# One token group's scores and exponentials placed ahead of the previous group's value product

**Trace summary.** One profiled execution on the slowest core, in us unless ns is written; L12 is line 12 of the kernel. 1 busy time (PEld: TensorE's weight loads), 2 busy tenths in 40 slices (PEclk: granted clock), 3 DMA queues, 4 the chain that ended last, 5 costly groups with the idle time before them and its releaser, 6 DMA issues.

```text
span 322.1 us, 8425 instructions
## 1 busy us (share of the span) xinstructions
PE 269.3 (84%) x3090; PEld 237.7 (74%) x3090; DVE 209.9 (65%) x565; ACT 150.5 (47%) x270; POOL 178.1 (55%) x160
## 2 busy tenths in 40 slices
PE   7879877900569999999999999999999999999420
PEld 2658656500339889999899998999899999999310
DVE  2646997679879886969697976465565646464200
ACT  1356864586325575747464742434334342424000
POOL 4522642022148786878788785657566665655120
PEclk9999989655599999999999999999999999999975
DMA  7999999515221767878777877878787877875117
GB/s 227 367 334 386 373 392 386 201 65 228 81 70 45 263 187 253 236 235 249 236 245 203 276 203 233 255 235 249 207 273 201 268 217 253 240 245 117 24 18 260
DMA packets 31848, 72.77 MB, mean 226 GB/s; under 512 B 4407, under 2 KB 18269, under 8 KB 31421
## 3 DMA queue, kind: packets, MB, share of 16 engines
q10 hardware_dynamic: 11117, 40.43, 32.2%
q0 software_dynamic: 8512, 9.99, 19.2%
q1 hardware_dynamic: 12176, 21.76, 19.2%
HBM read 27.06 MB, written 11.55 MB: 120 GB/s over the span
## 4 chain that ended last, share of the span: by engine, by line
PE 69%; DVE 15%; DMA 6%; issue 3%; ACT 2%; POOL 1%; SPq 1%; DVEq 0%; POOLq 0%; ACTq 0%
PE ps L1040 11%; PE ps L1042 10%; PE ps L1041 10%; PE ps L1057 9%; PE ps L1058 9%; PE ps L1059 9%; PE ps L1023 3%; DVE stats L626 3%; DMA z_rows<-arena 2%; DVE arena L775 2%; DMA xs<-in_x 2%; DVE xs L668 2%; PE ps L931 2%; DVE w L620 1%; PE ps L904 1%
## 5 line engine op out<-in xcount | busy, mean ns | idle before, releaser
L1040 PE MATMUL ps<-arena,xs 128*128 128x128 f16 x544 | 92.8, 219 | 1.5 <-issue 1.5
L1041 PE MATMUL ps<-arena,xs 128*128 128x128 f16 x544 | 92.9, 219 | 0.0
L1042 PE MATMUL ps<-arena,xs 128*128 128x128 f16 x544 | 92.9, 219 | 0.0
L577 ACT ACTIVATE ps<-ps 128x512 f32<-128x512 f32 x74 | 43.1, 582 | 99.8 <-PE ps L1042 96.0
L398 POOL DMA_INDIRECT z_rows<-arena x37 | 59.9, 1619 | 46.8 <-DVE arena L831 44.4
L1057 PE MATMUL ps<-w,arena 128*128 x296 | 81.3, 275 | 3.1 <-issue 3.1
L838 DVE SCALAR_TENSOR_TENSOR arena<-ps,arena 128x512 f16<-128x512 f32 x74 | 47.6, 686 | 53.7 <-ACT arena L583 53.7
L1059 PE MATMUL ps<-w,arena 128*128 x296 | 81.4, 275 | 1.0 <-issue 1.0
L1058 PE MATMUL ps<-w,arena 128*128 x296 | 81.3, 275 | 0.0
L380 POOL DMA_INDIRECT slot_w<-w_rows,arena x37 | 50.0, 1350 | 13.2 <-issue 11.0
L1040 PEld LDWEIGHTS ps<-arena,xs 128*128 128x128 f16 x544 | 53.2, 98 | 2.5 <-issue 2.5
(11 more groups left out here) (181 smaller groups left out, 340.5 us busy)
## 6 DMA issues: line engine op xcount, KB each, us to landing
xs<-w ACTq DMA_DIRECT2D x68, 512.0 KB
w<-in_L_ffn_W SPq DMA_DIRECT2D x16, 1024.0 KB, 13.8
xs<-in_x SPq DMA_DIRECT2D x4, 512.0 KB, 8.0
u_rows<-arena ACTq DMA_DIRECT2D x4, 512.0 KB, 5.7
z_rows<-xs ACTq DMA_DIRECT2D x1, 2048.0 KB, 6.3
out<-z_rows SPq DMA_DIRECT2D x2, 1024.0 KB, 7.0
arena<-u_rows,arena POOLq DMA_INDIRECT x39
slot_w<-w_rows,arena POOLq DMA_INDIRECT x37
```

The source lines that it names most:

```text
L577: act.activation(ps[:, 2 + half], ps[:, half], ACT.Silu, scale=1.0 / (W_SCALE * X_SCALE)).then_inc(silu_done, 1)
L1040: pe.matmul(o, hi[:, part], xh[:, s, k], start=(k == 0), stop=False)
L1041: pe.matmul(o, hi[:, part], xl[:, s, k], start=False, stop=False)
L1042: ins = pe.matmul(o, lo[:, part], xh[:, s, k], start=False, stop=(k == KD - 1))
```

**Timings so far.**

| | us |
|---|---|
| median of 3 runs | 328.66 |
| profiled execution | 323.85 |
| span of its profile | 322.1 |
| PE, DVE, ACT, POOL busy in the span | 269.3, 209.9, 150.5, 178.1 |
| start of the value adds (L668) of groups 0, 1, 2, 3 | 28.52, 38.75, 49.96, 59.94 |
| start of the scaling of the residual (L731) | 66.16 |
| start of the first counting product (L1003) | 71.36 |

**Reference program.**

```python
def _layernorm(x, axis=-1, eps=1e-05): ...

# attention: Wq, Wk, Wv are 256 x 256
q = query @ Wq + bq
k = key @ Wk + bk
v = value @ Wv + bv
scores = jnp.einsum('bik,bjk->bij', q, k)
A = jax.nn.softmax(BETA * scores, axis=-1)          # BETA = 1/16
return jnp.einsum('bij,bjk->bik', A, v)
...
# experts: E = 8, K = 2, H = 1024
xn = (x - mu) * jax.lax.rsqrt(var + EPS) * gamma + beta
probs = jax.nn.softmax(jnp.einsum('btd,ed->bte', xn, router_w) / TEMP, axis=-1)
w, idx = jax.lax.top_k(probs, K)
wdense = jnp.sum(jax.nn.one_hot(idx, E, dtype=w.dtype) * w[..., None], axis=-2)
h = jax.nn.silu(jnp.einsum('btd,edf->betf', xn, W1))
y = jnp.einsum('betf,efd->betd', h, W2)
return jnp.einsum('bte,betd->btd', wdense, y) + x
...
x = x + jnp.tanh(g_xattn[0]) * _L0_xattn_ref(_layernorm(x), ctx_1024, ctx_1024, ...)
x = x + jnp.tanh(g_ffn[0]) * _L0_ffn_ref(_layernorm(x), ...)
```

**Change tried.** The loops of ScalarE, VectorE and TensorE over the groups are put in another order. The scores alternate between PSUM banks 2 and 6, so that the router's scores of all groups lie in bank 7 and the setup's use of bank 6 moves to banks 4 and 7. The sums of exponentials and the spread of x are kept for two groups. Centring and exponentials of group t + 1 stand ahead of the value add of group t; the choice of a group's experts comes one loop sooner. The conversion of a weight chunk on ScalarE moves from behind the previous group's work to behind the copy of the turned probabilities. The filler products of TensorE (WARM) are moved.

```diff
@@ -53,7 +53,7 @@
 PEELED = len(LATE_LOWER)
 
 
-WARM = [20, 6, 8, 12, 4]
+WARM = [20, 8, 4, 4, 8, 12, 4]
 UNUSED = TOP * B * S
 
 
@@ -165,8 +165,12 @@
         r_bias = sb("r_bias", [P, E])
         vr = sb("vr", [P, B, E])
         vT = setup[:, 1536:1536 + KD * B * C].rearrange("p (k b c) -> p k b c", k=KD, b=B)
-        sd1 = sb("sd1", [P, G])
-        den = sb("den", [P, G])
+        sd1 = sb("sd1", [P, 2, G])
+        den = sb("den", [P, 2, G])
+
+        def score_bank(g):
+            return ps[:, 2 + 4 * (g % 2), 0:G * CX].rearrange("p (i c) -> p i c", i=G)
+
         lg_x = sb("lg_x", [P, 2, G, E])
         gb16 = sb("gb16", [P, KD, 2])
         stats = sb("stats", [P, G, 6])
@@ -501,38 +505,38 @@
                 act.wait_ge(u_made, g + 1)
                 act.dma_start(u_view[:, G * g:G * g + G, :], ub[:, g % 2]).then_inc(u_written[g], 16)
 
-            for n in FILL[0]:
-                upper(n)
+            def exponentials(g):
+                act.wait_ge(centred, g + 1)
+                for i in range(G):
+                    ins = act.activation(pr[:, g % 2, i], score_bank(g)[:, i, 0:C], ACT.Exp, scale=BETA,
+                                         bias=small[:, 0, i:i + 1], accum_out=den[:, g % 2, i:i + 1])
+                ins.then_inc(exped, 1)
+
+            exponentials(0)
+            act.wait_ge(setup_pe, 5)
+            copy(v_sb[0:C], ps[0:C, 3])
+            act.activation(tg[:], ps[:, 5, 400:402], ACT.Tanh).then_inc(gates_made, 1)
+            act.wait_ge(setup_pe, 6)
+            copy(vT, ps[:, 4, 0:KD * B * C].rearrange("p (k b c) -> p k b c", k=KD, b=B))
             for t in range(NG):
-                act.wait_ge(centred, t + 1)
-                for i in range(G):
-                    ins = act.activation(pr[:, t % 2, i], ps[:, 2, i * CX:i * CX + C], ACT.Exp, scale=BETA,
-                                         bias=small[:, 0, i:i + 1], accum_out=den[:, i:i + 1])
-                ins.then_inc(exped, 1)
-                if t == 0:
-                    act.wait_ge(setup_pe, 5)
-                    copy(v_sb[0:C], ps[0:C, 3])
-                    act.activation(tg[:], ps[:, 5, 400:402], ACT.Tanh).then_inc(gates_made, 1)
-                act.wait_ge(p_turned, t + 1)
-                act.activation(pT[0:C], ps[0:C, 3], ACT.Copy).then_inc(pT_made, 1)
                 if t + 1 < NG:
                     turned_x(t + 1)
                 if t == 0:
-                    act.wait_ge(setup_pe, 6)
-                    copy(vT, ps[:, 6, 0:KD * B * C].rearrange("p (k b c) -> p k b c", k=KD, b=B))
                     act.wait_ge(setup_pe, 7)
-                    copy(vr[0:C], ps[0:C, 6, 320:320 + B * E].rearrange("p (b e) -> p b e", b=B))
+                    copy(vr[0:C], ps[0:C, 7, 320:320 + B * E].rearrange("p (b e) -> p b e", b=B))
+                act.wait_ge(p_turned, t + 1)
+                act.activation(pT[0:C], ps[0:C, 3], ACT.Copy).then_inc(pT_made, 1)
+                for n in FILL[t]:
+                    upper(n)
                 if t >= 1:
                     norm_u(t - 1)
-                    if t == 1:
-                        norm_x(3)
-                    for n in FILL[t + 1][:1] if t >= 2 else ():
-                        upper(n)
                     store_u(t - 1)
-                for n in FILL[t + 1][t >= 2:]:
-                    upper(n)
-                if t == 0:
-                    norm_x(2)
+                if t + 1 < NG:
+                    exponentials(t + 1)
+                if t + 2 < NG:
+                    norm_x(t + 2)
+            for n in FILL[NG]:
+                upper(n)
             norm_u(NG - 1)
             store_u(NG - 1)
 
@@ -635,6 +639,10 @@
                 dve.tensor_scalar(x_bias[:, g % 2], mv[:, 0, g % 2, :, 0], -1.0, None, ALU.mult)
                 dve.tensor_scalar(var1[:, g % 2], mv[:, 0, g % 2, :, 1], EPS, None, ALU.add).then_inc(stats1, 1)
 
+            def spread_x(g):
+                dve.wait_ge(pow1, g + 1)
+                link(dve.tensor_tensor(sd1[:, g % 2], var1[:, g % 2], rstd1[:, g % 2], ALU.mult))
+
             def norm_x(g):
 
                 if g == 1:
@@ -648,17 +656,18 @@
             def centre(g):
 
                 dve.wait_ge(scored, g + 1)
-                scores = ps[:, 2, 0:G * CX].rearrange("p (i c) -> p i c", i=G)
-                dve.tensor_tensor(sd1[:], var1[:, g % 2], rstd1[:, g % 2], ALU.mult)
+                scores = score_bank(g)
+                if g >= 2:
+                    spread_x(g)
                 link(dve.tensor_reduce(small[:, 1], scores[:, :, 0:C], AX.X, ALU.max))
-                link(dve.tensor_tensor(lg_x[:, g % 2], scores[:, :, C:CX], sd1[:].unsqueeze(2).to_broadcast([P, G, E]),
+                link(dve.tensor_tensor(lg_x[:, g % 2], scores[:, :, C:CX], sd1[:, g % 2].unsqueeze(2).to_broadcast([P, G, E]),
                                        ALU.mult))
                 dve.tensor_scalar(small[:, 0], small[:, 1], -BETA, None, ALU.mult).then_inc(centred, 1)
 
             def attend(g):
 
                 dve.wait_ge(exped, g + 1)
-                link(dve.reciprocal(small[:, 2], den[:]))
+                link(dve.reciprocal(small[:, 2], den[:, g % 2]))
                 if g == 0:
                     dve.wait_ge(gates_made, 1)
                 link(dve.tensor_scalar(small[:, 3], small[:, 2], tg[:, 0:1], None, ALU.mult))
@@ -675,12 +684,12 @@
                 dve.tensor_scalar(var2[:, 0, g], var, 1.0 + EPS, EPS * EPS, ALU.mult, ALU.add)
                 dve.tensor_scalar(less_mean[:, g], mean, -1.0, None, ALU.mult)
                 dve.tensor_scalar(var2[:, 1, g], var, EPS, None, ALU.add).then_inc(stats2, 1)
+                dve.wait_ge(logits_done, g + 1)
+                dve.tensor_tensor(lg[:], ps[:, 7, 0:G * E].rearrange("p (i e) -> p i e", i=G),
+                                  small[:, 3].unsqueeze(2).to_broadcast([P, G, E]), ALU.mult).then_inc(u_logits_read, 1)
 
             def logits(g):
 
-                dve.wait_ge(logits_done, g + 1)
-                dve.tensor_tensor(lg[:], ps[:, 6 + g % 2, 0:G * E].rearrange("p (i e) -> p i e", i=G),
-                                  small[:, 3].unsqueeze(2).to_broadcast([P, G, E]), ALU.mult).then_inc(u_logits_read, 1)
                 dve.wait_ge(u_logits_read, g + 1)
                 link(dve.tensor_tensor(lg[:], lg[:], lg_x[:, g % 2], ALU.add))
                 dve.wait_ge(pow2, g + 1)
@@ -707,25 +716,27 @@
             variance_x(1)
             norm_x(0)
             norm_x(1)
+            for g in (0, 1):
+                spread_x(g)
             dve.wait_ge(rg_summed, 1)
             for b in range(B):
                 ins = dve.scalar_tensor_tensor(out=gk[:, :, b, C:CX], in0=ps[:, 2, 0:E].unsqueeze(1).to_broadcast([P, KD, E]),
                                                scalar=-1.0 / D, in1=rg[:], op0=ALU.mult, op1=ALU.add)
             ins.then_inc(rg_centred, 1)
+            variance_x(2)
+            centre(0)
             for t in range(NG):
-                centre(t)
-                if t + 2 < NG:
-                    variance_x(t + 2)
+                if t == 1:
+                    variance_x(3)
+                    dve.wait_ge(const_made, N_CONST)
                 for n in FILL[t]:
                     lower(n)
-                if t == 2:
-                    dve.wait_ge(const_made, N_CONST)
-                if t >= 2:
-                    choose(t - 2)
                 if t >= 1:
                     logits(t - 1)
+                    choose(t - 1)
+                if t + 1 < NG:
+                    centre(t + 1)
                 attend(t)
-            choose(NG - 2)
 
             dve.wait_ge(pow3, NG)
             link(dve.tensor_scalar(res_scale[:, 0], rstd2[:, 1], tg[:, 1:2], None, ALU.mult))
@@ -905,15 +916,16 @@
                 ins.then_inc(x_turned, 1)
 
             def score(g):
-                if g >= 1:
-                    pe.wait_ge(exped, g)
+                if g >= 2:
+                    pe.wait_ge(exped, g - 1)
                 b = g // 2
-                pe.matmul(ps[:, 2, 0:G * CX].rearrange("p (i c) -> p i c", i=G), ones_f[:],
-                          s_bias[:, b].unsqueeze(1).to_broadcast([P, G, CX]), start=True, stop=False)
+                if g > 0:
+                    keep_warm(WARM[3], 2 + 4 * (g % 2))
+                pe.matmul(score_bank(g), ones_f[:], s_bias[:, b].unsqueeze(1).to_broadcast([P, G, CX]), start=True, stop=False)
                 pe.wait_ge(xT_made, KD * (g + 1))
                 for i in range(G):
                     for k in range(KD):
-                        ins = pe.matmul(ps[:, 2, i * CX:(i + 1) * CX], xT[:, k, i * P:(i + 1) * P],
+                        ins = pe.matmul(score_bank(g)[:, i], xT[:, k, i * P:(i + 1) * P],
                                         gk[:, k, b], start=False, stop=(i == G - 1 and k == KD - 1))
                 ins.then_inc(scored, 1)
 
@@ -936,24 +948,25 @@
                 for k in range(KD):
                     for b in range(B):
```

(38 more changed lines are left out.)

**After the run.** The kernel now needs 3.4% more time.

| | before | after |
|---|---|---|
| median of 10 runs, us | 327.78 | 335.49 |
| lowest to highest | 322.39 to 331.37 | 334.08 to 340.70 |
| ratio after / before | | 1.0335, 95% interval 1.0283 to 1.0388 |

The kernel became slower by about 3%.

What follows compares the result with a forecast made beforehand. VectorE set the pace from about 20 to 66 us; the new order closes a ring. Ring 7.4 us plus losses at the end made 10 us, less 1 for missed slack: 9 us on 328.66, so 337.5 us, range 330 to 342.

Steps and rivals of the forecast that it cites:

- the conversions had slack before: ScalarE's weight-chunk conversions in the kernel before: said to have slack, since centring stood ahead of VectorE's lower half.
- the ring: Group loops, exponentials round through conversion and lower half to centring: about 14.2 us a round against 10.5, twice, 7.4 us lost.
- the centring of group 1 at the old time: Start of the two rounds on VectorE: centring of group 1 should come at about the old time, 32 to 33 us.
- The tail: End of the groups: logits of group 2 wait 1.2 us for GpSimd's power; choice of 2 no longer hidden, 1.5 us.
- Filler priced at nothing: TensorE's filler products, moved and slightly grown by the change: claimed to cost nothing.
- the delay passed on whole: Routing and TensorE-bound loop behind the groups: a delay of the groups' stretch reaches the end nearly whole.
- slack that it might have missed: Taken off the summed loss of 10 us for possibly overlooked slack: 1 us.
- The other side: Conversions and normalising do not gate VectorE, most of 6.9 us goes: 322 us; faster by over 2% had chance 0.10.
- the waits for the value product: VectorE in the group loops: three waits, 6.9 us in all, which the new order can remove.

**Why the prediction was right, and what it left out.**

The prediction was 337.5 us (330 to 342), slower by over 2% at 0.68. Measured were 335.49 us and a ratio of 1.0335 (1.0283 to 1.0388).

**The main cause.** In the loops of groups 0, 1 and 2 a chunk of expert weights is converted, the upper half on ScalarE (1.9 us) and then the lower half on VectorE (2.3 us). The change put the upper half behind two copies that wait for TensorE's turn of the next group's tokens, and VectorE's centring of the next group behind the lower half. Since the turn waits for ScalarE's normalising, and that stands behind the exponentials, which wait for the centring, the work closed into a ring. The prediction gave it 14.2 us a round; the two rounds took 13.5 and 14.3 us, against 10.2 and 11.2 us before. VectorE waited 14.4 us for conversions, where it had waited for none; 6.1 us of this lay in the two rounds, the rest ahead of the centring of group 1, which came 0.9 us sooner than before all the same. With the conversion alone moved into ScalarE's 2 us gap ahead of the copy, the kernel took 329.55 us instead of 335.49, and the scaling of the residual, which ends the groups, came at 70.06 us instead of 74.46. With the lower half alone moved behind the centring it took 331.11 us (70.31). With the conversion alone moved late in the kernel before it took 342.16 us against 327.43. So the place of the conversion is shown to be the largest part, 4.4 of the 8.3 us lost in the groups; most of the rest lies behind the centring of group 3.

**Why the conversions had slack before.** The prediction said: because the centring stood ahead of the lower half. That is not the whole reason. In the kernel before with its conversion late, the centring still stood ahead of the lower half, and the kernel took 342.16 us. The slack came from ScalarE, which made each conversion one loop ahead of its use.

**What the ring cost.** Predicted: 7.4 us, two rounds of 3.7 us above 10.5, with the centring of group 1 at the old time. Measured: 6.3 us for the two rounds, and the centring of group 1 0.9 us sooner, so that of group 3 came 5.4 us later. Of the 1.1 us between 7.4 and 6.3, 0.7 lie in the first round and 0.4 in the old rounds, which took 10.7 us on the mean and not 10.5. The first round had the turn that the prediction priced (1.04 us; 1.09 measured, at the full granted clock) and took 13.5 us, so the estimate of 14.2 had put the copy of the turned probabilities and the handovers 0.7 us too high. The second took 14.3 us only because its turn took 1.97 us; that it fits the estimate is luck. The kernel before has both values of the turn too, 1.04 and 1.91 us.

**The tail.** Predicted: 1.2 us of wait for GpSimd's power and 1.5 us of choice that is no longer hidden, 2.7 us. Measured: 2.9 us (12.4 us from the maxima of group 3 to the scaling before, 15.3 after), but of other parts. The two named terms are there: 1.2 us of wait, and 1.5 us more wait for the last power (2.3 against 0.8). The prediction left out that the value add and moments of group 2 now stand behind that point (about +4.2 us), that the choice of group 1 moved ahead of it (-1.5) and that the wait for the value product of group 3 went (-2.5). These nearly cancel, so that the total fits is in part luck. With the choice of group 2 alone put back, the stage was 1.0 us shorter, not 1.5, and the median of 335.60 us no different.

**Filler priced at nothing, and the delay passed on whole.** In the groups the first is right within 1 us: without TensorE's 24 filler products of the loop over groups the scaling came at 74.50 us, with them at 74.46; where the first turn took 1.97 us in both, the maxima of group 3 came 0.8 to 1.0 us later with filler. For the total it is wrong: that kernel took 331.16 us. In its profile the last value of the tiles waited 5.33 us, in the changed kernel's 9.99. TensorE's pauses behind the branch that follows the tiles were 3.1 instead of 5.9 us, and the 24 products there took 1.9 us less, at a granted clock of 1.00 instead of 0.56. In the kernel before the pauses were 4.1 us and the last value waited 7.66 us, so the change also lost 2.3 us there. The delay was therefore not only passed on; of the 10.4 us between the two spans, 8.3 arose in the groups, 0.4 in the routing and 1.7 behind the first expert product.

**The sum.** The prediction added 7.4 and 2.7 us for the groups and took 1 us off for slack that it might have missed. The groups lost 8.3 us, not 10.1, and no such slack showed: the spans differ by more than the groups lost. The 9 us forecast lie between the 7.7 us of the medians and the 10.4 us of the spans, in part by luck: the groups were put 1.8 us too high, and the 2.1 us lost behind them in the profiled executions at nothing. The executions of the kernel before spread from 322 to 331 us, by more than any of these terms.

**The other side.** The prediction's strongest way to a faster kernel (322 us) needed conversions that gate nothing. Even with the conversion in its best tried place the kernel took 329.55 us, ratio 1.0096 (0.9994 to 1.0198): the waits for the value product had shrunk from 6.9 to 1.0 us, but the value add of group 2 stood in the tail instead, and the scores gated VectorE in turn (1.4 us at 54.22 us in that run).

What stays open is why the pauses at the branch were 4.1, 5.9 and 3.1 us in three programs that differ in the number and order of TensorE's products ahead of it. The Trainium skill, page "Runtime: NRT & Kernel Launch", section "Instruction fetch mechanics", says that a taken branch breaks the sequential prefetch of instructions, and that the engine stalls for the fetch when the target lies outside the two pages at hand. That the first pause stands right behind this branch agrees with it; no run here shows that the pauses are fetches. The kernel also loads a count of tiles and the place of an expert's weights there, and the runs do not tell these apart.

**What to carry to other kernels.**

When work is moved ahead across engines that each run in program order, follow it once round: if the list of pieces comes back to its start, its sum is the period, however idle each engine is. Background work such as a conversion belongs in a gap where its engine waits for another one, ahead of the wait rather than behind it; here the same three conversions cost 4.4 us more behind the wait than in it. And look at the stage's own landmarks before a total is read. The kernel without filler took 331.16 us, which is what it should have taken if the filler had slowed the groups; but its groups ended at 74.50 us against 74.46, and the time came back at the end of the program.

**What the runs showed of the hardware.**

- TensorE stood still at the branch behind the 37 tiles, for 4.1 us in the kernel before, 5.9 us after (5.6 in the other profiled execution) and 3.1 us without filler. Little of it is a wait for VectorE: in the kernel before, the last split that the next product reads ended at 299.40 us and the value add that empties its bank at 300.34, and the product began at 302.64; in the kernel after that value add ended at 308.48, and the product began at 312.09.
- The second piece of this pause keeps its place among the 24 products behind the branch, whatever the time. It stood behind 5 of them in all five profiled executions that have the changed kernel's TensorE instructions, behind 11 in both that have those of the kernel before, and behind 23 without filler. So it goes with a place in TensorE's program and not with another engine's work; what happens at that place is not shown.
- VectorE's lower half (128x2048, both inputs in SBUF, 2.3 us) holds GpSimd up. In the kernel before GpSimd's power of 128x4 took 3.01 and 2.98 us where it ran beside a lower half, and 1.01 us elsewhere; with the conversion moved earlier it took 2.86 us beside one. In the kernel after no such pair met, and each took 1.0 us. The Trainium skill, page "SBUF — State Buffer", section "SBUF: two separate sides", says that the port pair which the two engines share is held for a whole instruction, also by a VectorE instruction with two SBUF inputs, and that the other engine blocks; the rows agree. It did not set the end of the groups in any of these runs.
- The first turn in the ring took 1.09 us in one execution of the changed kernel and 1.97 us in another, with a granted clock of 1.00 and 0.73 between 30 and 40 us; the program was the same. Without filler it took 1.97 us at 0.83, so one cannot say from these runs that the filler keeps the clock up there.
